# End points' products of a convolution in x's column order: two halves of a bank interleaved word by word

## What was changed

The 256 columns of a quarter were written side by side into the left or right half of the bank. Now half 0 is written to the even words of the bank and half 1 to the odd ones, so that a bank holds a whole row of x per tile in x's order. ScalarE's copy reads and writes every second word. The addition to x no longer takes x's even and odd words apart: the rows 0 and 3 of all tiles are taken in one VectorE instruction of 1024 elements, where there were two of 512. The number and the size of the matmuls stay.

```diff
--- before.py
+++ after.py
@@ -280,8 +280,8 @@
 
             def keep_inner(u, c, summed=0):
                 b0 = END_BANKS[c][0]
-                m = prod[:, b0:b0 + 2, :].rearrange("p j (s n) -> p j s n", s=2)
-                f = kept(c)[:, :, :].rearrange("p j (s n) -> p j s n", s=2)
+                m = prod[:, b0:b0 + 2, :].rearrange("p j (n s) -> p j s n", s=2)
+                f = kept(c)[:, :, :].rearrange("p j (n s) -> p j s n", s=2)
                 wait_all(act, (inner_done, 2 * u + c + 1), (sums_ready, summed),
                          (pair_read, 4 * u + 3) if c == 0 else (x_done, 2 * u))
                 nc.scalar.activation(f[:, :, 0, :], m[:, :, 1, :], ACT.Copy, scale=unsc[:, 2, c:c + 1])
@@ -416,7 +416,7 @@
 
             def end_terms(l, c, q, half, opens, closes):
                 hi, lo = (v[:, E0 + l, :].rearrange("p (q c n) -> p q c n", q=4, c=CH) for v in (v_hi, v_lo))
-                bank = prod[:, END_BANKS[c][l], half * NCOL:(half + 1) * NCOL]
+                bank = prod[:, END_BANKS[c][l], :].rearrange("p (n s) -> p s n", s=2)[:, half, :]
                 n = 0
                 for ci in range(CH):
                     col = ci * C + c * P
@@ -656,11 +656,10 @@
                     nc.vector.scalar_tensor_tensor(f, prod[:, b0:b0 + 2, :].rearrange("p j n -> p (j n)"),
                                                    unsc[:, 0, c:c + 1], f, ALU.mult,
                                                    ALU.add).then_inc(end_read, 1)
-                    xe = xbuf[:, par, h, c, :].rearrange("p (t r m s) -> p r s t m", r=4, m=HW2, s=2)
-                    f = kept(c)[:, :, :].rearrange("p j (s t m) -> p j s t m", s=2, m=HW2)
+                    xe = xbuf[:, par, h, c, :].rearrange("p (t r w) -> p r t w", r=4, w=W)[:, 0:4:3]
+                    f = kept(c)[:, :, :].rearrange("p j (t w) -> p j t w", w=W)
                     wait_all(dve, (end_read, 2 * u + c + 1), (fours_added, u + 1))
-                    nc.vector.tensor_tensor(xe[:, 0], xe[:, 0], f[:, 0], ALU.add)
-                    nc.vector.tensor_tensor(xe[:, 3], xe[:, 3], f[:, 1], ALU.add).then_inc(x_done, 1)
+                    nc.vector.tensor_tensor(xe, xe, f, ALU.add).then_inc(x_done, 1)
 
             def unit(i, par, h, last=False):
                 u = 2 * i + h
```

## The program it belongs to

```python
def _gn(v, G=32, eps=1e-5):          # group norm, 32 groups over 256 channels
    ...
    return ((g - m) / jnp.sqrt(s + eps)).reshape(v.shape)

def _L0_conv_ref(x, weight):         # 3x3 convolution, padding 1, by FFT
    ...
# x: (32, 256, 64, 64) f32, weight: (256, 256, 3, 3)
x = x + _L0_conv_ref(_gn(x), L0_conv_weight)
```

## Where the time went without the edit

| | |
|---|---|
| measured time | median 2742.99 us of 3 (2741.58 to 2743.15) |
| profiled execution | 2743.33 us, span 2741.5 us |
| TensorE matmuls | 2679.9 us busy (98%), granted clock 0.992 |
| VectorE | 2557.5 us busy (93%) |
| ScalarE | 2123.0 us busy (77%) |
| GpSimd | 220.6 us busy (8%) |
| TensorE waits at the pairs (L411) | 27.6 us, of them 24.1 us once, in the first unit |
| TensorE waits at the end points (L424) | 10.2 us for ScalarE's copy (L288), 15 times; 2.5 us once for VectorE |

### Profiler output for the unedited kernel

One profiled execution on the slowest core, in us unless ns is written; L12 is line 12 of the kernel. 1 busy time (PEld: TensorE's weight loads), 2 busy tenths in 40 slices (PEclk: granted clock), 3 DMA queues, 4 the chain that ended last, 5 costly groups with the idle time before them and its releaser, 6 DMA issues. The chain is left out here.

```text
span 2741.5 us, 40879 instructions
## 1 busy us (share of the span) xinstructions
PE 2679.9 (98%) x15396; PEld 1511.0 (55%) x15396; DVE 2557.5 (93%) x2607; ACT 2123.0 (77%) x1868; POOL 220.6 (8%) x266
## 2 busy tenths in 40 slices
PE   3999999999999999999999999999999999999998
PEld 2455555555555555555555555555555555555555
DVE  8999999999999999999999999999999999999997
ACT  6877787777877878787777778878778777887773
POOL 0000000000000000000000000000000000000000
PEclk7999999999999999999999999999999999999999
DMA  3665665766756757656667567566566576575653
GB/s 134 143 170 117 169 164 120 175 153 131 176 138 144 174 112 172 169 116 171 155 128 176 141 142 173 135 148 171 123 161 171 116 172 162 122 176 135 149 115 92
DMA packets 73963, 405.36 MB, mean 148 GB/s; under 512 B 8208, under 2 KB 8208, under 8 KB 40848
## 3 DMA queue, kind: packets, MB, share of 16 engines
q0 software_dynamic: 36720, 133.71, 36.6%
q1 hardware_dynamic: 37152, 270.81, 26.2%
HBM read 136.58 MB, written 134.22 MB: 99 GB/s over the span
## 5 line engine op out<-in xcount | busy, mean ns | idle before, releaser
L411 PE MATMUL prod<-v_hi,u_hi 128*128 128x504 f16 (+1 forms) x3072 | 1168.2, 380 | 27.6 <-DVE v_lo L582 24.1
L411 PE MATMUL prod<-v_lo,u_hi 128*128 128x504 f16 (+1 forms) x3072 | 1168.1, 380 | 0.0
L411 PE MATMUL prod<-v_hi,u_lo 128*128 128x504 f16 (+1 forms) x3072 | 1167.9, 380 | 0.0
L265 ACT ACTIVATE v_lo<-item 128x2048 f16<-128x2048 f32 x255 | 487.1, 1910 | 365.4 <-DVE item L557 218.3
L424 PE MATMUL prod<-v_hi,ue_hi 128*128 128x256 f16 x2048 | 559.8, 273 | 12.7 <-ACT first L288 10.2
L424 PE MATMUL prod<-v_lo,ue_hi 128*128 128x256 f16 x2048 | 559.6, 273 | 0.0
L424 PE MATMUL prod<-v_hi,ue_lo 128*128 128x256 f16 x2048 | 559.5, 273 | 0.0
L411 PEld LDWEIGHTS prod<-v_hi,u_hi 128*128 128x128 f16 x3072 | 301.0, 98 | 385.8 <-issue 25.9
L411 PEld LDWEIGHTS prod<-v_hi,u_lo 128*128 128x128 f16 x3072 | 301.1, 98 | 364.4 <-issue 2.2
L411 PEld LDWEIGHTS prod<-v_lo,u_hi 128*128 128x128 f16 x3072 | 301.1, 98 | 356.9 <-issue 1.4
L269 ACT ACTIVATE v_hi<-item 128x2048 f16<-128x2048 f32 x255 | 484.3, 1899 | 0.0
(11 more groups left out here) (101 smaller groups left out, 2323.8 us busy)
## 6 DMA issues: line engine op xcount, KB each, us to landing
xbuf<-in_x_dram SPq DMA_DIRECT2D x128, 1024.0 KB, 6.6
out_dram<-xbuf SPq DMA_DIRECT2D x128, 1024.0 KB, 4.2
v_lo<-item POOLq DMA_DIRECT2D x255, 512.0 KB, 5.9
xbuf<-in_L_conv_weight_dram SPq DMA_DIRECT2D x1, 1152.0 KB, 5.1
item<-in_L_conv_weight_dram SPq DMA_DIRECT2D x1, 1152.0 KB, 7.4
```

The costliest lines, as they stand in the source:

```text
L265: nc.scalar.activation(v_lo[:, k, :], item[:, k % 2, :], ACT.Copy, scale=-1.0).then_inc(nhi_ready, 1)
L411: ins = nc.tensor.matmul(bank[:, :, o0:o1], w[:, 2 * k + b, col:col + P], v[:, ci, :, b, o0 + kw - 1:o1 + kw - 1], start=(n == 0), stop=(n ...
```

## On the chip

Change in run time: +23.3%.

The kernel after the change took 3381.75 us (median of 5, 3381.39 to 3382.10) beside 2743.15 us before in the same comparison: a ratio of 1.2329, 95% interval 1.2312 to 1.2346. It is slower by 639 us.

A forecast was written before the change was run, and what follows sets the result against it. TensorE was taken as the bound: 657 us of slower end-point matmuls, less about 5 us of hidden waits, gave 2743 + 652 = 3395 us. The 8-in-10 range was 2738 to 3410 us.

The forecast's parts named there:

- two peaks: Whole kernel: slower at 3395 us, or unchanged at 2742 us; chances faster 0.03, same 0.24, slower 0.73.
- TensorE is the bound: Whole kernel: TensorE busy 98% of the span; per unit 31.12 us of row pairs, then 10.48 us of end points.
- a word written alone costs a whole pair of neighbouring words: End-point matmuls' output: 216.1 instead of 109.2 ns each, 6144 x 106.9 ns = 657 us more.
- any non-contiguous pattern slows matmuls significantly: End-point output: the skill page's rule, by which the end points slow too; no size given, no run yet showing it.
- The hint it was read from: Row-pair matmuls: 504 columns take 217 ns, 512 take 215, as if columns went in pairs of neighbouring words.
- The strongest way to the other side: 504-column cost comes from input reads or row count, the strided write is free, time stays 2742 us; chance 1 in 4.
- Waits that the slower matmuls hide: TensorE's waits on the chain: about 5 us taken off the 657 us of slower end points.
- VectorE's saving: Additions of 694 and 686 ns become one of about 1281: 13 us, off the chain except some 0.2 us.

## Review

### Why the prediction came out right, and which of its steps did not

The change made the matmuls of the end points write every second word of a bank instead of neighbouring words, and joined two additions of VectorE into one. The main cause of the 639 us: each of the 6144 end-point matmuls writes 256 single words, each alone in its pair of an even word and the odd one behind it, and then takes 215.8 ns instead of 109.2. TensorE was busy for 98% of the span before, so all of it, 6144 x 106.7 ns = 655 us, falls on the chain; waits and a slow stretch that vanished took some 14 us off. With that write alone put back the kernel took 2753.9 us instead of 3381.75. The forecast time was 3395 us, at one of two peaks; the range of 2738 to 3410 us held both, so that the result lies in it says little. What speaks for the account is the cost of one matmul and the total.

- The step that TensorE is the bound, with every end-point matmul on the chain: right. The unit of 41.60 us (31.12 + 10.48) became one of 51.84 us (31.12 + 20.72), and nothing else in it moved.
- The step that a word written alone costs a whole pair of neighbouring words, so that 256 columns cost what 512 do: right, and shown. It was forecast at 216.1 ns and measured at 215.8. Runs of two words that begin at an even word ran at 109.2 ns in spite of the gaps (10.48 us for 96); the same runs begun at an odd word took 214.2 ns and 3371.63 us in total.
- The Trainium skill, page "PSUM — Partial Sum Buffer", section "Specifications (TRN2)", puts the cacheline at 8 bytes and says that any non-contiguous pattern slows matmuls significantly. The first half agrees: the unit of cost here is a pair of 4-byte words. The second is too wide: runs of two words with gaps between them, each begun at an even word, lost nothing (109.2 ns), and there the measurement decides.
- The hint it was read from, that a 504-column matmul (rows of 63) takes as long as one of 512: it led to the right number, but was poorer evidence than the prediction made of it. When the outer column taps were cut to rows of 62 columns, one beginning its output at an even word and the other at an odd one, both still took 216 ns, where aligned output pairs alone asked for 209 and 216. Rows of 60 took 209 ns for both, where they asked for 209 and 202. Breaks between rows or odd beginnings at the input play in as well (which of them stays open), so the 504-column rows could not say that the pairing sits at the output. That part of the right forecast was luck.
- The strongest way to the other side, that the 504-column cost comes from the input's reads or the number of rows and the strided write is free: wrong in what it concludes, as the write took 215.8 ns; its first half is in part open, by the rows of 62 and 60. With the input read at every second element and the output left side by side, the end points took 113.3 ns, so a stride at the input costs next to nothing.
- Waits that the slower matmuls hide, about 5 us: mis-sized, and no row was given for the figure. It was 11.4 us of waits (12.7 down to 1.3) and 2.7 us of matmuls at the 1.2 GHz level in the first unit, which the kernel after keeps at 2.4 GHz. That is most of the 13 us between 3395 and 3381.75.
- VectorE's saving, 128 x 99 ns = 13 us of its time, at most 10 us off the waits and otherwise off the chain: wrong in sign where it can be seen. With the one addition as the only change the kernel took 2753.22 us against 2743.56. VectorE's busy time fell by 10.0 us (2557.5 to 2547.5). The sum of the means was no measure of it: the joined addition took 1225 ns and not 1281, but the two of 694 and 686 ns overlap, the second beginning 0.60 us after the first. And VectorE's stop at the seam of its loop, before the first instruction of the next trip, grew from 3.86 to 5.08 us, each trip over two images from 167.03 to 167.76 us, and TensorE's waits for ScalarE from 10.2 to 20.5 us. In the kernel after, these waits vanish behind the slower end points, 1.3 us being left.
- ScalarE's copies, for which the prediction had no term: with a stride they took 719 to 736 ns instead of 682 to 689 (with the matmuls' write put back), and cost nothing clear of noise. With them and the one addition the kernel took 1.0044 times the time of the kernel before (interval 1.0027 to 1.0061), with the one addition alone 1.0038 times (1.0024 to 1.0053).

The Trainium skill, page "Runtime: NRT & Kernel Launch", section "Instruction fetch mechanics", says that a taken branch whose target lies outside the current window of pages must fetch it before execution goes on. The stop at the seam, 5.08 us with nothing waited for, would fit this, but no run here shows a fetch at that place: the queue that carries instructions moved 80 packets in the whole execution both with the stop of 3.86 us and with that of 5.08. Why the seam takes longer stays open.

### What to carry to other kernels

Let a matmul's f32 output reach a bank in whole pairs of words that begin at an even word: two halves can share a bank in runs of two at no cost (10.48 us for 96 matmuls here), while single words double the time of each matmul (20.72 us). Put the reordering on an engine that has time to spare, and test a rearrangement of TensorE's output by the matmul's start-to-start distance before weighing what it saves elsewhere; here the joined additions freed 10.0 us of VectorE's time in the whole kernel, 0.16 us per unit, and TensorE paid 10.24 us per unit. Where engines follow each other closely round a loop, fewer instructions can make the loop longer, by 0.73 us a trip and 10 us in all here, so such a saving has to be timed. Add up distances from start to start and not mean durations where instructions of an engine overlap.

### What was not expected of the hardware

- Alignment by one word decides a factor of two: runs of two output words took 109.2 ns per matmul from even words and 214.2 ns from odd ones.
- Leaving columns out of rows does not pay at once: in a matmul of eight rows, rows of 62 and 63 columns cost as much as rows of 64 (216 ns), and rows of 60 took 209 ns, which is 62/64 of that.
- A read of the f16 input at every second element costs 4 ns on 109, where the same stride on the f32 output costs 107.
- VectorE stood still for 3.86 us at the seam of its loop, and for 5.08 us with one instruction less per channel block.
